# Folding two attention heads on the lower and upper 64 rows of TensorE

**Profile.** One profiled execution on the slowest core, in us unless ns is written; L12 is line 12 of the kernel. 1 busy time (PEld: TensorE's weight loads), 2 busy tenths in 40 slices (PEclk: granted clock), 3 DMA queues, 4 the chain that ended last, 5 costly groups with the idle time before them and its releaser, 6 DMA issues. The chain is left out here.

```text
span 871.0 us, 13262 instructions
## 1 busy us (share of the span) xinstructions
PE 801.2 (92%) x4368; PEld 642.5 (74%) x4368; DVE 700.4 (80%) x1727; ACT 479.9 (55%) x1091; POOL 273.1 (31%) x250
## 2 busy tenths in 40 slices
PE   6989997979999999997689998559999999999997
PEld 4758886758888889886647887546777777777775
DVE  4478877278988988797268886758999999999998
ACT  5688862744434444441078883425666666666664
POOL 0044440121001010100014442006566656666653
PEclk9999997989999999999999999569999999999999
DMA  9000000055454555656000000136575766666671
GB/s 300 4 0 2 1 1 25 1 172 154 152 165 127 180 142 163 164 161 167 1 1 1 2 1 2 36 78 148 131 159 131 160 137 153 139 149 150 138 155 56
DMA packets 64724, 87.34 MB, mean 100 GB/s; under 512 B 38544, under 2 KB 48528, under 8 KB 58128
## 3 DMA queue, kind: packets, MB, share of 16 engines
q1 hardware_dynamic: 64368, 85.82, 38.4%
q10 hardware_dynamic: 288, 0.68, 0.2%
HBM read 66.04 MB, written 20.45 MB: 99 GB/s over the span
## 5 line engine op out<-in xcount | busy, mean ns | idle before, releaser
L1134 POOL TENSOR_TENSOR f1e_scaled<-f1e_gate,f1e_comb 128x512 f32<-128x512 f32 x128 | 167.1, 1306 | 161.2 <-ACT f1e_gate L1215 105.6
L1267 DVE TENSOR_TENSOR f1e_hid_lo<-f1e_hid,f1e_hid_hi 128x512 fp32r<-128x512 f32 x132 | 190.9, 1446 | 0.1
L1222 ACT ACTIVATE f1e_hid_hi<-f1e_hid 128x512 fp32r<-128x512 f32 x132 | 83.5, 633 | 71.7 <-DVE f1e_hid L1263 59.5
L1215 ACT ACTIVATE f1e_gate<-f1e_g 128x512 f32<-128x512 f32 x132 | 78.9, 598 | 39.0 <-PE f1e_g L1143 31.7
L1263 DVE TENSOR_TENSOR f1e_hid<-f1e_scaled,f1e_u 128x512 f32<-128x512 f32 x128 | 86.3, 674 | 8.2 <-POOL f1e_scaled L1134 8.2
L943 DVE TENSOR_TENSOR f0t_mixed<-f0t_act_w,f0t_weight 128x512 f32<-128x512 f32 x64 | 42.4, 682 | 39.6 <-PE f0t_weight L736 39.5
L736 PE MATMUL f0t_weight<-f0t_row_in,f0t_key_in 128*128 128x128 f32 x512 | 66.3, 280 | 6.6 <-DMA f0t_row_in<-slot_rows 6.6
L798 ACT ACTIVATE f0t_act_w<-f0t_feed 128x512 f32<-128x512 f32 x64 | 38.0, 597 | 61.5 <-PE f0t_feed L717 61.4
L736 PEld LDWEIGHTS f0t_weight<-f0t_row_in,f0t_key_in 128*128 128x128 f32 x512 | 64.3, 196 | 9.4 <-DMA f0t_row_in<-slot_rows 7.6
L830 POOL TENSOR_TENSOR f0t_rows<-f0t_ex,f0t_inverse 128x64 f32<-128x64 f32 x16 | 6.5, 408 | 195.5 <-DVE f0t_bar L896 195.5
L717 PE MATMUL f0t_feed<-main_xnT,early_downT 128*128 128x256 f32 x256 | 62.7, 393 | 5.0 <-ACT f0t_act_w L798 5.0
(11 more groups left out here) (221 smaller groups left out, 1766.7 us busy)
## 6 DMA issues: line engine op xcount, KB each, us to landing
f1e_comb<-comb_rows SPq DMA_DIRECT2D x64, 512.0 KB, 6.4
slot_keys<-f0t_key_out SPq DMA_DIRECT2D x16, 1024.0 KB, 3.9
f1e_raw<-in_pairs SPq DMA_DIRECT2D x32, 192.0 KB, 6.5
slot_rows<-f0t_row_out SPq DMA_DIRECT2D x16, 128.0 KB, 3.7
f0t_row_in<-slot_rows SPq DMA_DIRECT2D x128, 16.0 KB, 3.3
main_x<-in_x SPq DMA_DIRECT2D x1, 1024.0 KB, 10.0
early_downT<-in_downT SPq DMA_DIRECT2D x1, 1024.0 KB, 8.4
early_up<-in_up SPq DMA_DIRECT2D x1, 1024.0 KB, 10.4
```

The lines of the kernel that those rows point to most:

```text
L1134: nc.gpsimd.tensor_tensor(scaled[:, n % 2, :], gate[:, n % 2, :], comb[:, pair % 2, 512 * g:512 * g + 512], ALU.mult).then_inc(scaled_read ...
L1215: nc.scalar.activation(gate[:, n % 2, :], g_bank[n % 2][:, :], ACT.Silu).then_inc(silu_ready, 1)
L1222: nc.scalar.activation(hid_hi[:, n % RING, :], hid[:, n % RING, :], ACT.Copy).then_inc(hi_ready, 1)
L1267: nc.vector.tensor_tensor(hid_lo[:, n % RING, :], hid[:, n % RING, :], hid_hi[:, n % RING, :].bitcast(F32), ALU.subtract).then_inc(lo_read ...
```

**Starting point.**

| what | before |
|---|---|
| time, median of 3 runs (us) | 871.95 (870.59 to 873.36) |
| the profiled execution's own time (us) | 873.02 |
| its span (us) | 871.0 |
| mean granted PE clock, of full speed | 0.962 |
| PE busy (us, share) | 801.2 (92%) |
| DVE busy | 700.4 (80%) |
| ACT busy | 479.9 (55%) |
| POOL busy | 273.1 (31%) |
| first setup, until the first instruction behind its barrier | 0 to 42.38 us |

**Reference program.**

```python
def _L0_xattn_ref(x, context, Wq, Wk, Wv, Wo):      # DIM 128, H 16, DH 64
    q = (x @ Wq).reshape(B, L, H, DH).transpose(0, 2, 1, 3)
    k = (context @ Wk).reshape(B, R, H, DH).transpose(0, 2, 1, 3)
    v = (context @ Wv).reshape(B, R, H, DH).transpose(0, 2, 1, 3)
    attn = jax.nn.softmax(jnp.einsum('bhld,bhrd->bhlr', q, k) * SCALE, axis=-1)
    out = jnp.einsum('bhlr,bhrd->bhld', attn, v)
    return out.transpose(0, 2, 1, 3).reshape(B, L, INNER) @ Wo
...
    x = x + _L0_xattn_ref(_layernorm(x), ctx, Wq, Wk, Wv, Wo)     # x (4, 512, 128), ctx (4, 77, 128)
    x = x + _L0_ffn_ref(_layernorm(x), ...)
    x = x + _L1_xattn_ref(ctx, ctx, _layernorm(x), ...)
    x = x + _L1_ffn_ref(_layernorm(x), ...)
```

**Patch.** Two heads are folded as a pair. The weights of an even head lie on rows 0 to 63 and those of an odd head on rows 64 to 127, where the loads already put them; each fold now takes only its 64 rows of weights and of the projection. The order is key even, key odd, value even, value odd, each into the next of the six banks. The zeros, DVE's four memsets of 64 x 1024 that wrote them, and the wait for them are gone. ACT and DVE take the banks in the new order.

```diff
@@ -325,8 +325,8 @@
-        x_loaded, k_loaded, v_loaded, fold_loaded, ident_loaded, eps_ready, padded, zeroed = (
-            m.sem(n) for n in ("x_loaded", "k_loaded", "v_loaded", "fold_loaded", "ident_loaded", "eps_ready", "padded", "zeroed"))
+        x_loaded, k_loaded, v_loaded, fold_loaded, ident_loaded, eps_ready, padded = (
+            m.sem(n) for n in ("x_loaded", "k_loaded", "v_loaded", "fold_loaded", "ident_loaded", "eps_ready", "padded"))
...
@@ -362,17 +362,20 @@
                     nc.tensor.matmul(banks[n % NB][:, 0:CTX], w[:, P * c:P * c + P], ctxT[:, :], start=True, stop=True).then_inc(proj, 1)
 
             pe.wait_ge(fold_loaded, 64)
-            pe.wait_ge(zeroed, 1)
-            for h in range(HEADS):
-                c = h // 2
+            for c in range(HEADS // 2):
                 for i, (w, kv) in enumerate(((wqT, kT), (wo, vT))):
-                    n = 2 * h + i
-                    if n < 4:
-
-                        pe.wait_ge(kv_kept, 16 - 4 + n + 1)
-                    if n >= NB:
-                        pe.wait_ge((keys_kept, values_kept)[i], (n - NB) // 2 + 1)
-                    nc.tensor.matmul(banks[n % NB][:, 0:CTX], w[:, h, :], kv[:, c, :], start=True, stop=True).then_inc(folded, 1)
+                    for odd in range(2):
+                        n = 4 * c + 2 * i + odd
+                        rows = slice(64 * odd, 64 * odd + 64)
+                        if n < 4:
+
+                            pe.wait_ge(kv_kept, 16 - 4 + n + 1)
+                        if n >= NB:
+                            if i == 0:
+                                pe.wait_ge(values_kept, 2 * (c - 2) + odd + 1)
+                            else:
+                                pe.wait_ge(keys_kept, 2 * (c - 1) + odd + 1)
+                        nc.tensor.matmul(banks[n % NB][:, 0:CTX], w[rows, 2 * c + odd, :], kv[rows, c, :], start=True, stop=True).then_inc(folded, 1)
             pe.wait_ge(ident_loaded, 16)
             norm.tensor(pe)
 
@@ -397,26 +400,24 @@
             act.wait_ge(eps_ready, 1)
             norm.scalar_deviation(act)
             keys = keyT[:, :].rearrange("p (b h k) -> p b h k", b=BATCH, h=HEADS)
-            for n in range(0, 2 * HEADS, 2):
+            for h in range(HEADS):
+                n = 4 * (h // 2) + h % 2
                 act.wait_ge(folded, n + 1)
-                nc.scalar.activation(keys[:, :, n // 2, :], banks[n % NB][:, 0:CTX].rearrange("p (b k) -> p b k", b=BATCH), ACT.Copy,
+                nc.scalar.activation(keys[:, :, h, :], banks[n % NB][:, 0:CTX].rearrange("p (b k) -> p b k", b=BATCH), ACT.Copy,
                                      scale=64 ** -0.5).then_inc(keys_kept, 1)
             norm.scalar_keep(act)
             keep_turned(nc, act, value, banks, turned, turned_kept, TURNS)
 
         @block.vector
         def _(dve):
-            for w in (wqT, wo):
-                nc.vector.memset(w[0:64, 1:HEADS:2, :], 0.0)
-                last = nc.vector.memset(w[64:P, 0:HEADS:2, :], 0.0)
-            last.then_inc(zeroed, 1)
             dve.wait_ge(x_loaded, 16)
             norm.vector_moments(dve)
             values = valueT[:, :, 0:ALL_KEYS].rearrange("p b (h k) -> p b h k", h=HEADS)
-            for n in range(1, 2 * HEADS, 2):
+            for h in range(HEADS):
+                n = 4 * (h // 2) + 2 + h % 2
                 dve.wait_ge(folded, n + 1)
-                nc.vector.tensor_copy(values[:, :, n // 2, :], banks[n % NB][:, 0:CTX].rearrange("p (b k) -> p b k", b=BATCH)).then_inc(values_kept, 1)
-                norm.vector_scale(n // 2)
+                nc.vector.tensor_copy(values[:, :, h, :], banks[n % NB][:, 0:CTX].rearrange("p (b k) -> p b k", b=BATCH)).then_inc(values_kept, 1)
+                norm.vector_scale(h)
 
 
 def keep_turned(nc, act, value, banks, turned, turned_kept, turns):
```

**Forecast.** PE's folds bound the fold stage, then DVE's copies and scaling would. Gains of 4.1 us (DVE's end) and 0.5 (transposes) less 0.2 (split pairs) make 4.4 us: 867.5 us predicted, range 866.0 to 870.6.

**Outcome.** Change in run time: -0.56%.

| what | before | after |
|---|---|---|
| time, median of 17 runs each (us) | 871.25 | 866.17 |
| ratio, 95% interval | | 0.9944 (0.9927 to 0.996) |
| span of the profiled execution (us) | 871.0 | 868.3 |
| mean granted PE clock | 0.962 | 0.962 |
| first copy of a folded value starts (us) | 20.46 | 20.60 |

The change gives 4.9 us by the ratio (3.5 to 6.4 by its interval), and the first setup ends 3.79 us earlier in the trace. The execution that was profiled after the change was the slowest of its 17 (870.6 us), so the two spans differ by 2.7 us only.

What follows compares the result with a forecast made beforehand.

Steps and rivals of the forecast that it cites:

- PE limits, then DVE: Fold stage: PE limits at 1.03 us a head; overlapped it needs about 0.52, so DVE limits at 0.65.
- Where the copies of folded values start: Fold stage: the copies still begin at 20.46 us, set by the load of x and the statistics.
- Split pairs, 0.2 us: Fold stage: some pairs are split because their two waits are answered at different times, a loss of 0.2 us.
- DVE's end: Fold stage: DVE's last scaling ends at about 30.9 us instead of 35.03, a gain of 4.1 us.
- Transposes of x, 0.5 us: After the folds: all but the last four transposes fit in before DVE is done, some 0.5 us more gained.
- The sum: First setup: 4.1 us from DVE's end plus 0.5 for transposes minus 0.2 for split pairs, 4.4 us gained.
- The memsets: Before the folds: the memsets given up ended before DVE's long wait for x and count for nothing.
- The halves don't overlap, 872 us: Rival, fold stage: PE keeps 1.03 us a head, time stays at 872 us; chance of within 0.3%: 0.18.
- The way to slower: No overlap, and a lowered clock in the value transposes costs 3 us more, 875 us; slower by over 0.3%: 0.05.

**Why the prediction was right, and the term that it sized wrongly.**

**The main cause.** The folds of two heads on different halves of PE's rows run side by side. PE's two folds a head took 1.03 us and were the limit; now DVE's copy and scaling, 0.64 us a head, are. The first setup ends at 38.59 instead of 42.38 us, and the kernel takes 866.2 us instead of 871.3 (ratio 0.9944, 0.9927 to 0.996). Two kernels bracket the cause. With the new order but 128 rows a fold, the setup took 21.92 us from the first value copy on, exactly as before, and the time was 872.3 us (ratio 1.0017, 0.9993 to 1.0040). With 64 rows a fold but neighbours on the same half, the pace stayed 1.04 us a head and the time was 873.3 us (ratio 1.0018, 0.9993 to 1.0042); only where the lower half met the upper did eight matmuls go in the time of little over four. Neither the order nor the fewer rows gains anything; it takes both.

**PE limits, then DVE.** Forecast: PE limits at 1.03 us a head, and after the change DVE does at 0.65. Measured 0.64, without a gap once PE was at full clock. The Trainium skill, "TensorEngine Tiling (Array Packing)", PSUM Bottleneck, says that tiling speeds up TensorE but not the copies out of PSUM, which may then limit. By that rule the gain ends at DVE's pace, and the trace agrees, with the scaling of x beside the copies.

**Where the copies of folded values start.** Forecast: at 20.46 us, unmoved. Measured 20.60; it hangs on the load of x and the statistics, and lay between 20.46 and 20.79 us in the six traces, with and without the change.

**Split pairs, 0.2 us: the term that was sized wrongly.** The prediction allowed 0.2 us for pairs torn apart by their two waits. They cost nothing: in a kernel where four unused matmuls filled PE's stall ahead of the seventh fold, DVE kept 0.64 us a head although every fold still had its own wait. What did cost was the clock. PE, now faster, filled the six banks sooner and idled 2.24 us instead of 1.66 until the statistics let ACT and DVE free them. Behind that the granted clock stood at 0.50 for 3 us and DVE ran dry for 0.68 us. With the stall filled it stayed at 1.00 and the setup was 0.82 us shorter. The forecast had no term for the clock in the folds. So DVE's end moved by 3.25 us, not 4.1: 16 heads took 11.18 us instead of the 10.35 that they take at full clock, and the start was 0.14 us later.

**Transposes of x, 0.5 us.** Forecast: all but the last four go before DVE is done. Measured: eight of sixteen did. These transposes have two banks of their own, four to a bank, so the other eight wait for ACT to copy out the first; the forecast had left that wait out. The gap between the last scaling and the first value transpose shrank from 1.39 to 0.85 us, 0.54 us. The size held, the step behind it did not, and that is luck.

**The sum.** Forecast 4.4 us; in the traces the setup gives 3.25 + 0.54 = 3.79, and 4.6 with PE's stall filled. In the times the change gives 4.9 us (3.5 to 6.4), an interval that contains them all. The measured 866.17 us lies at the low edge of the range (866.0 to 870.6): 0.7 us of the distance from the forecast 867.5 comes from the start of the sum, a median of 3 runs (871.95) that 17 runs put at 871.25. The missing clock term made the gain of the setup smaller, and the times show more than the setup gave, though within their interval; that the total came out near is in part luck.

Where the rest of the 4.9 us comes from stays open. From the first matmul of the attention to the first of the second setup the trace shows 97.51 us before and 96.10 after. In the kernel before, the clock fell to 0.50 about 14 us into this stretch; in the changed one it did not. But a fall alone doesn't cost 1.4 us: with PE's stall filled the clock fell 9 us in and the stretch took 96.09 us; with the new order over 128 rows it fell 12 us in, and 96.44; with neighbours on the same half 14 us in, and 97.41; with the memsets put back it did not fall, and 96.09. So what a fall costs seems to hang on where it comes, and one trace of each kernel doesn't show that the change moves it. Behind the stretch these traces differ by up to 4 us (729.2 to 733.3 us to the end; 730.8 before, 733.3 after), in no order that follows the end of the setup, and the times can't resolve the rest.

**The memsets.** Forecast: giving up DVE's four memsets of zeros gains nothing, as they end before DVE's long wait for x. With them put back the setup took the same 17.99 us from the first copy and ended at 38.49 us. The time, 868.5 us (ratio 0.9934 to 0.9996), is too wide to add anything.

**The rivals.** "The halves don't overlap, 872 us" fell. The way to slower was no overlap and a lowered clock in the value transposes, 875 us. There was overlap, and the value transposes kept their 4.53 us; the clock did fall, but in the folds, where it cost 0.8 us.

**What to carry to other kernels.**

A contraction of 64 rows that stands padded or alone on PE leaves room for a second one: put neighbours in issue order on different halves, or nothing is won. Here neighbours were in different banks throughout; no run had two in one bank. Price the gain by the next engine in the chain, here DVE's 0.64 us against PE's 0.52, not by halving PE. And look at what the faster engine does where it must wait anyway: here finishing early made its idle stretch longer, 2.24 us instead of 1.66, and the clock took back 0.8 us.

**What the runs showed of the hardware.**

Matmuls on different halves did not only overlap, they also started out of program order. In the steady part of the changed kernel two key folds (four matmuls) stand in the program ahead of two value folds; its timeline shows:

```profile
26.08 0.90 PE L378 MATMUL a0s_b<-a0s_kT,a0s_wqT 64*128 64x308 f32 x3
...
26.60 0.42 PE L378 MATMUL a0s_b<-a0s_vT,a0s_wo 64*128 64x308 f32 x1
...
26.82 0.42 PE L378 MATMUL a0s_b<-a0s_kT,a0s_wqT 64*128 64x308 f32 x1
26.86 0.64 PE L378 MATMUL a0s_b<-a0s_vT,a0s_wo 64*128 64x308 f32 x2
```

The first value matmul (lower half) starts at 26.60 us, 0.22 us ahead of the last key matmul (upper half). The upper half was late because its key fold had waited for its bank; once that fold had begun, the lower half went on at once instead of waiting for its second matmul. The same shows with 64 rows and neighbours on the same half, where the last even head meets the first odd one: four key matmuls of both heads start from 24.93 us, ahead of the four value matmuls from 25.45 us, though the value fold of the first head stands in the program before the key fold of the second. This fits the finding that split waits cost nothing. The Trainium skill, "TensorE: Matmul & The Clock Gate", Part 3, describes the overlap of different row groups, which the trace bears out, and says that matmuls keep strict order in start and end; the recorded starts here differ, and the measurement decides. Their ends are modelled in the profile and say nothing on it.
